# Causal attention on a context: four heads' scores in one go, the mask added by VectorE

### What is the reference?

```python
# x = x + _L1_xattn_ref(_layernorm(x), ctx_2048, ctx_2048)
for kj, vj, j0 in chunks:                       # reference: chunks of 256 keys, running maximum
    scores = einsum('bhqd,bhkd->bhqk', q, kj) * D ** -0.5
    scores = where(j0 + k_off > q_idx, -inf, scores)
    new_m = maximum(m, scores.max(-1))
    exp_c = exp(scores - new_m)
    new_s = s * exp(m - new_m) + exp_c.sum(-1)
    out = out * (s / new_s) * exp(m - new_m) + einsum('bhqk,bhkd->bhqd', exp_c / new_s, vj)
```

### What does the change do?

The mask matmuls and their rounded operands go. The scores of all four heads are issued pass by pass, after all the early transposes and after all four exponentials of the unit before; the last pass signals after heads 1 and 3. VectorE adds the mask to the last 128 columns of each pair of banks in place, waits for that, and then reduces.

```diff
-        mask_r = sb("e_mask_r", [P, P], F32R)
-        ident_r = sb("e_ident_r", [P, P], F32R)
...
@@ scalar
-                act.wait_ge(loaded_mask, 16)
-                nc.scalar.copy(mask_r[:], mask[:]).then_inc(mask_done, 1)
-                nc.scalar.copy(ident_r[:], core.ident[:]).then_inc(mask_done, 1)
@@ tensor
-                pe.wait_ge(mask_done, 2)
...
-                def scores(u, half):
+                def scores(u):
                     t, g, cols = u // NG, u % NG, cols_of(u)
-                    if g == 0 and half == 0:
+                    if g == 0:
                         pe.wait_ge(prep_done, prepared("q", t))
                     if u > 0:
-                        pe.wait_ge(prob_done, HG * (u - 1) + 2 * half + 2)
+                        pe.wait_ge(prob_done, HG * u)
                     keys_at = t // TPB % 2
-                    two = range(2 * half, 2 * half + 2)
                     for a, b in ((qt_hi, kt_hi), (qt_hi, kt_lo), (qt_lo, kt_hi)):
-                        for j in two:
+                        for j in range(HG):
                             r = slice(D * j, D * (j + 1))
-                            nc.tensor.matmul(bank[j][:, 0:cols], a[r, t % 2, g], b[r, keys_at, g, 0:cols], start=a is qt_hi and b is kt_hi, stop=False)
-                    for j in two:
-                        last = nc.tensor.matmul(bank[j][:, cols - P:cols], ident_r[:], mask_r[:], start=False, stop=True)
-                    last.then_inc(s_ps, 1)
+                            last = nc.tensor.matmul(bank[j][:, 0:cols], a[r, t % 2, g], b[r, keys_at, g, 0:cols],
+                                                    start=a is qt_hi and b is kt_hi, stop=a is qt_lo)
+                            if a is qt_lo and j % 2:
+                                last.then_inc(s_ps, 1)
...
                 for u in range(UNITS + 3):
-                    early = chunks(u - 1) - 1 if 0 < u <= UNITS else 0
-                    for i in range(min(early, 2)):
+                    for i in range(chunks(u - 1) - 1 if 0 < u <= UNITS else 0):
                         turn(u - 1, i)
                     if u < UNITS:
-                        scores(u, 0)
-                    for i in range(2, early):
-                        turn(u - 1, i)
-                    if u < UNITS:
-                        scores(u, 1)
+                        scores(u)
@@ vector
                 dve_stats(dve)
+                dve.wait_ge(loaded_mask, 16)
...
                         dve.wait_ge(s_ps, 2 * u + j // 2 + 1)
+                        own = psum[:, j:j + 2, cols - P:cols]
+                        nc.vector.tensor_tensor(own, own, mask[:].unsqueeze(1).to_broadcast([P, 2, P]), ALU.add).then_inc(masked, 1)
+                        dve.wait_ge(masked, 2 * u + j // 2 + 1)
                         nc.vector.tensor_reduce(neg_top[:, t % 2, h:h + 2], psum[:, j:j + 2, 0:cols], AX.X, ALU.max, negate=True)\
                             .then_inc(top_done, 1)
```

More of the change, by code:

```diff
@@ L1861, in phase_e @@
         attn = sb("e_attn", [P, 2, E])
-        scaled, mask_done = sem("e_scaled"), sem("e_mask_done")
+        scaled, masked = sem("e_scaled"), sem("e_masked")
         loaded_ctx, loaded_mask = [sem(f"e_loaded_ctx{b}") for b in range(NB)], sem("e_loaded_mask")
```

### What does the profiler show before the change?

How to read it: one execution, slowest core, us unless ns; L and a number is a source line. 1 busy time by engine, 2 the same in 40 slices (tenths; PEclk the granted TensorE clock), 3 DMA queues, 4 the chain that set the end, 5 groups by cost and what they waited for, 6 DMA issues and landing times. The chain is left out here.

```text
span 2339.6 us, 34958 instructions
## 1 busy us (share of the span) xinstructions
PE 1775.8 (76%) x11180; PEld 1475.7 (63%) x11180; DVE 1469.4 (63%) x2718; ACT 590.4 (25%) x1482; POOL 996.5 (43%) x952
## 2 busy tenths in 40 slices
PE   6999925358958999999973656579999938676653
PEld 5888714346958999999963545456666626555542
DVE  5555569966214666565546988746666542777776
ACT  2222210122112333333321111026546532111110
POOL 3545400004769998887017542023333111524433
PEclk9999957678988999999986888759989768888876
DMA  9900020012556777776445321020000020000000
GB/s 346 381 14 1 1 72 0 0 45 99 207 188 197 245 241 228 237 230 204 134 150 163 116 82 53 0 74 2 1 2 2 1 91 1 10 9 13 9 14 18
DMA packets 101365, 227.08 MB, mean 97 GB/s; under 512 B 12528, under 2 KB 17264, under 8 KB 101104
## 3 DMA queue, kind: packets, MB, share of 16 engines
q1 hardware_dynamic: 71344, 130.40, 16.1%
q0 software_dynamic: 28160, 92.30, 12.4%
q10 hardware_dynamic: 1728, 2.55, 0.3%
HBM read 129.26 MB, written 95.94 MB: 96 GB/s over the span
## 5 line engine op out<-in xcount | busy, mean ns | idle before, releaser
L1437 PE MATMUL bank<-r_up_hi,r_xt_hi 128*128 x508 | 183.1, 360 | 10.4 <-POOL r_down_lo L1373 10.4
L1439 PE MATMUL bank<-r_up_lo,r_xt_hi 128*128 x508 | 172.0, 339 | 0.0
L1438 PE MATMUL bank<-r_up_hi,r_xt_lo 128*128 x508 | 171.5, 338 | 0.0
L1623 POOL DMA_INDIRECT d_picked<-y_slots,c_slot_i x96 | 104.6, 1090 | 139.8 <-POOLq L109 112.4
L2009 ACT ACTIVATE e_prob<-bank,e_neg_top 128x128 f32<-128x128 f32 (+3 forms) x256 | 132.5, 524 | 105.7 <-DVE e_neg_top L2163 96.1
L2163 DVE TENSOR_REDUCE e_neg_top<-bank 128x2 f32<-128x256 f32 (+3 forms) x128 | 104.8, 824 | 85.8 <-PE bank L2071 85.2
L1504 DVE TENSOR_TENSOR r_ht_lo<-bank,r_ht 128x128 fp32r<-128x128 f32 x127 | 37.1, 292 | 165.9 <-ACT r_ht L1396 165.9
L2361 POOL TENSOR_TENSOR f_var<-f_var,f_neg_half_h 128x16 f32<-128x16 f32 x16 | 52.6, 3286 | 192.2 <-DVE f_var L2572 192.2
L948 POOL DMA_INDIRECT x_slots<-c_xn,c_slot_i x96 | 93.9, 978 | 81.2 <-DVE c_slot_i L1194 52.3
L2081 PE MATMUL bank<-ident,e_prob 128*128 128x128 f32 x640 | 114.6, 303 | 17.2 <-DVEq L2154 7.8
L1370 POOL TENSOR_TENSOR r_up_lo<-r_up_raw,r_up_hi 128x1536 fp32r<-128x1536 f32 x32 | 111.9, 3498 | 0.0
(11 more groups left out here) (388 smaller groups left out, 5492.8 us busy)
## 6 DMA issues: line engine op xcount, KB each, us to landing
r_rows<-x_slots SPq DMA_DIRECT2D x127, 256.0 KB, 3.2
y_slots<-r_y SPq DMA_DIRECT2D x127, 256.0 KB, 2.6
x_slots<-c_zeros SPq DMA_DIRECT2D x15, 2048.0 KB, 19.3
r_up_raw<-in_wg_all_dram POOLq DMA_DIRECT2D x32, 384.0 KB, 4.1
r_up_raw<-in_wu_all_dram POOLq DMA_DIRECT2D x32, 384.0 KB, 4.7
r_down_raw<-in_wd_all_dram POOLq DMA_DIRECT2D x32, 256.0 KB, 5.2
r_down_raw<-in_wd_all_dram POOLq DMA_DIRECT2D x64, 128.0 KB, 5.9
b_w<-in_ctx_dram SPq DMA_DIRECT2D x4, 1024.0 KB, 9.0
```

Of the source, the lines that this page charges most:

```text
L1437: nc.tensor.matmul(out, xt_hi[:, u.slot(2), c], hi, start=c == 0, stop=False)
L1438: nc.tensor.matmul(out, xt_lo[:, u.slot(2), c], hi, start=False, stop=False)
L1439: last = nc.tensor.matmul(out, xt_hi[:, u.slot(2), c], up_lo[:, k, c, :].rearrange("p a n -> p (a n)"), start=False, stop=c == EC - 1)
L1623: nc.gpsimd.indirect_dma_start(out=picked[:, n % 2, k], out_offset=None, in_=routing.y_slots, in_offset=bass.IndirectOffsetOnAxis(ap=routi ...
```

### How fast was the old version?

| | |
|---|---|
| median of 3 runs | 2355.34 us (2343.13 to 2355.7) |
| profiled execution, its own time | 2341.35 us |
| its span | 2339.6 us |
| mean granted TensorE clock over the span | 0.855 of full speed |
| busy in the span | PE 1775.8, PEld 1475.7, DVE 1469.4, ACT 590.4, POOL 996.5 us |
| busy in the stretch 1530 to 1880 us | PE 323.00, PEld 232.91, DVE 217.72, ACT 184.00, POOL 105.72 us |
| DVE reductions of `phase_e` (L2163) | 128, from 1544.9 to 1878.6 us |

### What did the forecast say?

The prediction took a unit's round trip, not a full engine, as the bound: 40 us wide plus 13 narrow, less about 10 for the clock, 43 us slower than 2398, shaded to 2395 us; 8 in 10 between 2350 and 2435.

### What happened to the run time?

New time over old: 1.0143, so slower.

The changed kernel took 2381.78 us (median of 4 runs, 2377.5 to 2384.19) against 2349.24 us for the kernel before (4 runs with those added beside it, 2337.18 to 2355.7). The ratio is 1.0143, 95% interval 1.0092 to 1.0194: 33 us slower.

What follows compares the result with a forecast made beforehand.

Steps and rivals of the forecast that it cites:

- the bound is a round trip, not a full engine: In the loop of 64 units no engine is full; a unit's round trip bounds it, 5.42 us at 512 columns.
- The rival, TensorE's queue as the limit: TensorE's queue busy nearly throughout, so about 0.5 us a unit comes off, 32 us: 2323 us; chance of faster 0.12.
- four heads pass as fast as two: In TensorE's score passes, four heads would take no longer than two; part of the case for 2323 us.
- The wide units, taken as +1.25 us each, 40 us: 32 units of 384 and 512 columns: 1.26 for additions, less 0.31 wait, plus 0.30 net for later scores, each.
- the wait for the second pair that it called hidden: Second pair of mask matmuls, hidden under VectorE's first reduction; the 0.31 us wait between reductions goes.
- The later start of the scores: Scores wait for four exponentials and three transpose pieces; with the other two heads' passes 0.8 us, less 0.50 for mask matmuls.
- The additions, taken as 1.26 us a unit: Two mask additions on VectorE, say 0.43 us each plus 0.2 wait before each reduction, all on the round trip.
- The narrow units, taken as +13 us: 32 narrow units lose the overlap of their halves but were more bound by TensorE: about 0.4 us each.
- less 10 given back by the clock: Where the granted clock is at its lower level, the lighter TensorE gives back about 10 us.

### Why the prediction had the direction and the size, and which step failed

The main cause of the measured slowdown (2349 to 2382 us, ratio 1.0143) is one step of the new order. The exponentials of a unit of 384 or 512 columns are transposed in four pieces. The new order puts the third piece ahead of the next unit's scores in TensorE's queue, and that piece needs a PSUM bank that VectorE frees by copying the first piece. The scores, which need nothing of it, wait behind. With only this step put back, the additions and the merged scores kept, the ratio fell to 1.0015 (0.9978 to 1.0051).

The price belongs to the order, not to the additions. In the profiled loop, computing four heads in one go instead of in two halves costs the wide units (31 of 384 and 512 columns) 32 us with the mask added by VectorE, 24 with it on TensorE and 27 with no mask at all. With the additions and the third piece put back these units take 195 us, against 196 in two halves. Nor do the additions make VectorE's copy late: in the 512-column units it starts on the mean 2.8 us after the unit's second reduction, in the kernel before and in the changed one.

Moving the mask to VectorE in the old order gave a ratio of 0.9992 (0.996 to 1.0024). That is level because the wide units lost 14 us and the narrow ones (128 and 256 columns) gained 12. All four heads in one go with the mask still on TensorE gave 1.0029 (0.9996 to 1.0063), because the narrow units gained 19 us and hid the wide units' 24. With the mask on VectorE that gain is not there: merging costs the narrow units 4 us.

*What was forecast.* 2395 us, within 2350 to 2435, slower with chance 0.76. Measured 2381.78: the direction and the range held, and the forecast loss of 43 us stands against 33 in the runs (38 us in the profiled loop).

*That the bound is a round trip, not a full engine.* This held. TensorE lost 46 us of busy time in the stage, and the stage grew by 38 us. The rival, TensorE's queue as the limit with a time of 2323 us, did not come; but its assumption that four heads pass as fast as two was right, and the mask matmuls were worth 47 us in the old order (no mask at all: ratio 0.9798), 0.73 in each unit.

*The wide units, taken as +1.25 us each, 40 us.* They lost 46 us in the trace, 1.48 each. The forecast had the exchange of the mask as +0.45 a unit (1.26 for the additions, less 0.50 for a pair of mask matmuls and 0.31 for the wait between two reductions, which is the wait for the second pair that it called hidden). In the old order it measured 0.44. The later start of the scores, for the third piece and the other two heads' passes, was taken as 0.8 and measured 1.03. So the mechanism was right and named, bank and all, and a little too small. It is about 0.6 us in a plain unit (6.49 to 5.90 with the piece put back), but 1.4 or so in the third unit of a tile, where VectorE has finished rows to do before the copy (8.28 at a granted clock of 1.0 with the piece ahead, 6.86 at a lower one, 0.92, with it put back). Only a plain unit had been read. The other two heads' passes cost nothing that the runs show.

*The additions, taken as 1.26 us a unit.* In the new order they took 0.92: without any mask the changed kernel ran at a ratio of 0.9891, 59 us less over 64 units. An addition took 427 ns, as estimated, but the reduction behind it starts 0.04 us after its end, where 0.2 had been allowed for the wait. The Trainium skill, page "VectorE: DVE Perf Modes", section "The DRAIN you can't avoid", tells of eight chained copies that took the same time with a semaphore after each as with one after the last. The trace agrees only nearly: an addition that waits for nothing starts 1.14 us after the start of a reduction of 1.23, 0.09 before its recorded end, so the wait is worth about 0.1 us here, an estimate.

*The narrow units, taken as +13 us, less 10 given back by the clock.* This is the step that failed, by its sign: the narrow units gained 8 us. Those of 256 columns went from 5.73 to 5.22 us on the mean, those of 128 stayed (3.64 and 3.65). The sum charged them for losing the overlap of their halves, but without a mask merging costs them nothing (119.2 us in either order). And it gave them no credit for the mask matmuls but what the clock gives back: these were worth 31 us in them in the old order (149.8 against 119.2), more than the 23 that the additions cost in the new one. The granted clock was indeed low there in the kernel before (0.84 and 0.66 in the units of 128 and 256 columns). That it would fall in the wide units as well, from 0.98 and 1.0 to 0.78 and 0.84, was not foreseen. With the stage's clock brought from 0.77 to 0.88 by issuing the matmuls by the values twice, the ratio was 1.0125 (1.0064 to 1.0186), not to be told from 1.0143, and 6 us came off the profiled loop.

*How good the number is.* In part it is luck: the wide units came out 6 us above their term and the narrow ones, clock included, 11 us below theirs, and the two errors offset each other.

What stays open: the third piece was not put back with the mask on TensorE or without a mask, so that it is the price of merging there too is argued from the like sums and the like chain of waits. Why merging helps the narrow units only with the mask matmuls is not shown. The times by width come from one profiled execution of each kernel, and the clock differed between them. The kernel with merged scores and the piece put back (1.0015) and the one in halves (0.9992), both with additions, differ by less than their intervals.

### What carries over to other kernels?

Before moving a step forward in an in-order queue, follow each buffer that it needs to the instruction that frees it, and look at what stands behind the step: a late copy is handed on to work that needs nothing of it. Put what closes the round trip (here the scores) ahead of what only waits for a buffer. A change that looks free over the whole may be a gain in one kind of unit and a loss in another; split the loop by kind of unit before adding two such changes, and put single steps of the order back. Price a step of a loop in its worst-loaded unit too, not only in a plain one.

### What did the runs show of the hardware?

Four row groups pass as fast as two. A row group is the 32 partitions that one head's matmul contracts. At a granted clock of 1.0, in 512-column passes of the kernel before, two matmuls of 32 partitions each, the starts are 0.23 us apart; in the changed kernel with the third piece behind, four matmuls a pass, they are 0.23 apart as well:

```profile
1863.35 0.39 PE L2069 MATMUL bank<-e_kt_lo,e_qt_hi 32*128 32x512 f32 x2
1863.58 0.39 PE L2069 MATMUL bank<-e_kt_hi,e_qt_lo 32*128 32x512 f32 x2
```

```profile
1622.82 0.41 PE L2061 MATMUL bank<-e_kt_lo,e_qt_hi 32*128 32x512 f32 x4
...
1623.05 0.41 PE L2061 MATMUL bank<-e_kt_hi,e_qt_lo 32*128 32x512 f32 x4
```

The Trainium skill, page "TensorEngine Tiling (Array Packing)", section "Key Properties", says that different tiles can load weights and multiply in parallel; the starts above agree.

The granted clock did not follow TensorE's busy share in this stage: it was 0.87 with PE busy 94% of it, 0.77 with 72%, and 0.88 once the value matmuls were doubled, though PE's busy share was then only 75% (275.35 of 367 us).
